# x turned by PE transposes in a stage of its own, a new first score pair, and finer tasks in the engines' orders

## The diff under test

- The identity is no longer part of the score matmul: a new stage `xr` transposes x into PSUM, and `sc` adds the scores into the same banks once the item's moments are read. `st0` waits for `xr` alone.
- Ten fills at the head instead of nine; fewer in the front's list and behind the last product.
- The first two score pairs are exchanged: the first has two full tiles (`EQUAL` is `[P, OWN, P, OWN]`).
- `tu` and `pv` are split in halves; `mk` (mask into PSUM) parts from `e`, `xt` from `ff`, `m2` and `cn` from `op`, `em` from `es`, `ri` from `dn`.
- GpSimd builds the mask later, behind the loop's first sums, and the deviation is the variance times its inverse root instead of a power.

```diff
 
-TILES = [[(0, P, 0, P)], [(1, P, 0, OWN), (5, 0, OWN, OWN)], [(0, 0, 0, P)], [(1, 0, 0, P)], [(2, 0, 0, P)],
+TILES = [[(0, 0, 0, P)], [(1, 0, 0, P)], [(0, P, 0, P)], [(1, P, 0, OWN), (5, 0, OWN, OWN)], [(2, 0, 0, P)],
          [(3, 0, 0, P)], [(4, 0, 0, OWN), (6, 0, OWN, OWN)], [(7, 0, 0, OWN)]]
 NT = len(TILES)
 ROWS_OF = [sum(n for _, _, _, n in parts) for parts in TILES]
 
 PAIRS = NT // 2
...
 
 
...
-ORDER_PE = [("fill", 1), ("sw", 0), ("sb", 0), ("sc", 0), ("fill", 1), ("mix", 0), ("sc", 1), ("kv", 0), ("sc", 2),
-            ("pt", 0), ("x1", 0), ("fill", 1), ("fill", 1), ("fill", 1), ("fill", 1), ("fill", 1), ("fill", 1),
-            ("sc", 3), ("pt", 1), ("nt", 0), ("x1", 1), ("vp", 0), ("pt", 2), ("kp", 0), ("x1", 2), ("pt", 3),
-            ("nt", 1), ("x1", 3), ("qp", 0), ("kp", 1), ("nt", 2), ("nt", 3), ("vp", 1), ("kp", 2), ("kp", 3)]
-ORDER_DVE = [("sw", 0), ("sb", 0), ("st0", 0), ("mix", 0), ("as", 0), ("st0", 1), ("pn", 0), ("st0", 2), ("as", 1),
-             ("st1", 0), ("pn", 1), ("no", 0), ("st0", 3), ("as", 2), ("st1", 1), ("pn", 2), ("as", 3), ("pn", 3),
-             ("no", 1), ("st1", 2), ("st1", 3), ("no", 2), ("vo", 0), ("no", 3), ("vo", 1)]
...
-ORDER_POOL = [("r0", 0), ("r0", 1), ("r0", 2), ("r1", 0), ("r0", 3), ("ma", 0), ("r1", 1), ("kb", 0), ("r1", 2),
-              ("r1", 3), ("gr", 0), ("wf", 0), ("kb", 1), ("rw", 0), ("rw", 1), ("xo", 0), ("lp", 0), ("rw", 2),
-              ("xo", 1), ("rw", 3), ("lp", 1)]
-LOOP_PE = [("fill", 1), ("sc", 0), ("vp", 2), ("vp", 3), ("tu", 0), ("sc", 1), ("tu", 1), ("rr", 0), ("wf", 1),
-           ("pv", 0), ("tu", 2), ("sc", 2), ("rr", 1), ("tu", 3), ("pv", 1), ("tu", 4), ("op", 0), ("sc", 3),
-           ("tu", 5), ("rr", 2), ("zT", 0), ("pv", 2), ("tu", 6), ("e", 0, 0), ("e", 0, 1), ("tu", 7), ("rr", 3),
-           ("op", 1), ("pv", 3), ("tt", 0, 0), ("oz", 1), ("tt", 0, 1), ("rx", 0, 0), ("tp", 0, 0), ("tp", 0, 1),
-           ("zT", 1), ("rx", 0, 1), ("e", 1, 0), ("e", 1, 1), ("wt", 0, 0), ("fill", 1), ("wt", 0, 1), ("tt", 1, 0),
-           ("ff", 0), ("rx", 1, 0), ("tt", 1, 1), ("tp", 1, 0), ("rx", 1, 1), ("tp", 1, 1), ("wt", 1, 0),
-           ("wt", 1, 1), ("ff", 1), ("fill", 1), ("fill", 1), ("fill", 1), ("fill", 1), ("fill", 1), ("fill", 1),
-           ("fill", 1), ("fill", 1), ("fill", 1)]
-LOOP_DVE = [("mx", 0), ("mx", 1), ("vo", 2), ("tu", 0), ("rc", 0), ("vo", 3), ("mx", 2), ("tu", 1), ("mx", 3),
-            ("rc", 1), ("at", 0), ("tu", 2), ("mx", 4), ("tu", 3), ("mx", 5), ("wf", 0), ("at", 1), ("tu", 4),
-            ("rc", 2), ("op", 0), ("mx", 6), ("tu", 5), ("mx", 7), ("at", 2), ("rc", 3), ("tu", 6), ("e", 0, 0),
-            ("tu", 7), ("e", 0, 1), ("dn", 0, 0), ("at", 3), ("oh", 1), ("dn", 0, 1), ("op", 1), ("n1", 0, 0),
-            ("n1", 0, 1), ("e", 1, 0), ("e", 1, 1), ("uT", 0), ("dn", 1, 0), ("dn", 1, 1), ("n1", 1, 0),
-            ("n1", 1, 1), ("x3", 0), ("uT", 1), ("x3", 1), ("ff", 0), ("ff", 1)]
...
+ORDER_PE = [("xr", 0), ("sw", 0), ("fill", 1), ("xr", 1), ("sc", 0), ("sb", 0), ("fill", 1), ("fill", 1), ("xr", 2),
+            ("mix", 0), ("sc", 1), ("kv", 0), ("pt", 0), ("x1", 0), ("sc", 2), ("pt", 1), ("fill", 1), ("fill", 1),
+            ("x1", 1), ("xr", 3), ("nt", 0), ("sc", 3), ("pt", 2), ("kp", 0), ("vp", 0), ("pt", 3), ("nt", 1),
+            ("x1", 2), ("x1", 3), ("qp", 0), ("vp", 1), ("nt", 2), ("nt", 3), ("kp", 1), ("kp", 2), ("kp", 3)]
+ORDER_DVE = [("sw", 0), ("st0", 0), ("st0", 1), ("sb", 0), ("as", 0), ("mix", 0), ("pn", 0), ("as", 1), ("st0", 2),
+             ("pn", 1), ("st1", 0), ("as", 2), ("no", 0), ("st0", 3), ("pn", 2), ("st1", 1), ("as", 3), ("no", 1),
+             ("pn", 3), ("st1", 2), ("st1", 3), ("vo", 0), ("no", 2), ("no", 3), ("vo", 1)]
...
+ORDER_POOL = [("r0", 0), ("r0", 1), ("r0", 2), ("r1", 0), ("r0", 3), ("r1", 1), ("wf", 0), ("gr", 0), ("r1", 2),
+              ("r1", 3), ("xo", 0), ("kb", 0), ("xo", 1), ("rw", 0), ("rw", 1), ("ma", 0), ("rw", 2), ("kb", 1),
+              ("rw", 3), ("lp", 0), ("lp", 1)]
+LOOP_PE = [("fill", 1), ("sc", 0), ("vp", 2), ("vp", 3), ("fill", 1), ("tu", 0, 0), ("tu", 0, 1), ("sc", 1),
+           ("rr", 0), ("tu", 1, 0), ("wf", 1), ("tu", 1, 1), ("pv", 0, 0), ("tu", 2, 0), ("tu", 2, 1), ("pv", 0, 1),
+           ("sc", 2), ("tu", 3, 0), ("rr", 1), ("tu", 3, 1), ("pv", 1, 0), ("pv", 1, 1), ("tu", 4, 0), ("tu", 4, 1),
+           ("op", 0), ("sc", 3), ("rr", 2), ("tu", 5, 0), ("tu", 5, 1), ("zT", 0), ("pv", 2, 0), ("pv", 2, 1),
+           ("tu", 6, 0), ("mk", 0, 0), ("tu", 6, 1), ("e", 0, 0), ("mk", 0, 1), ("tu", 7, 0), ("e", 0, 1),
+           ("tu", 7, 1), ("rr", 3), ("op", 1), ("pv", 3, 0), ("pv", 3, 1), ("tt", 0, 0), ("oz", 1), ("tt", 0, 1),
+           ("tp", 0, 0), ("rx", 0, 0), ("tp", 0, 1), ("zT", 1), ("mk", 1, 0), ("rx", 0, 1), ("e", 1, 0),
+           ("mk", 1, 1), ("fill", 1), ("e", 1, 1), ("fill", 1), ("wt", 0, 0), ("wt", 0, 1), ("tt", 1, 0),
+           ("tt", 1, 1), ("tp", 1, 0), ("rx", 1, 0), ("fill", 1), ("rx", 1, 1), ("tp", 1, 1), ("wt", 1, 0),
+           ("wt", 1, 1), ("fill", 1), ("xt", 0), ("xt", 1), ("ff", 0), ("ff", 1), ("fill", 1), ("fill", 1),
+           ("fill", 1), ("fill", 1)]
+LOOP_DVE = [("mx", 0), ("mx", 1), ("vo", 2), ("vo", 3), ("tu", 0), ("rc", 0), ("mx", 2), ("mx", 3), ("tu", 1),
+            ("tu", 2), ("at", 0), ("rc", 1), ("wf", 0), ("mx", 4), ("tu", 3), ("mx", 5), ("at", 1), ("tu", 4),
+            ("rc", 2), ("op", 0), ("m2", 0), ("cn", 0), ("mx", 6), ("tu", 5), ("mx", 7), ("at", 2), ("tu", 6),
+            ("rc", 3), ("em", 0, 0), ("em", 0, 1), ("es", 0, 0), ("tu", 7), ("es", 0, 1), ("dn", 0, 0), ("at", 3),
+            ("dn", 0, 1), ("oh", 1), ("ri", 0, 0), ("op", 1), ("m2", 1), ("cn", 1), ("n1", 0, 0), ("ri", 0, 1),
+            ("n1", 0, 1), ("em", 1, 0), ("es", 1, 0), ("em", 1, 1), ("es", 1, 1), ("dn", 1, 0), ("ri", 1, 0),
+            ("dn", 1, 1), ("ri", 1, 1), ("n1", 1, 0), ("uT", 0), ("n1", 1, 1), ("uT", 1), ("x3", 0), ("x3", 1),
+            ("ff", 0), ("ff", 1)]
...
-            far = score_rhs[:, 2 * XW - P:2 * XW]
-            select(far, [[-1, P]], 0, 1, ALU.not_equal, 1.0).then_inc(ident_ready, 1)
...
                 power(rstd_y[:, :], ve_y[:, :], OWN_TILES).then_inc(ry_done, 1)
-                pool.wait_ge(half_ready, 2)
-                pool.tensor_tensor(dev1[:, :], ve1[:, 0], half_pos[:, :], ALU.pow).then_inc(dev_done, 1)
+                pool.wait_ge(rs1_done, 1)
+                pool.tensor_tensor(dev1[:, :], ve1[:, 0], rstd1[:, 0], ALU.mult).then_inc(dev_done, 1)
...
                     dve.tensor_copy(score_b[:, :], PS[:, SB_BANK, 0:NK]).then_inc(sb_sb, 1)
                 elif name == "st0":
-                    dve.wait_ge(s0_ps, i + 1)
+                    dve.wait_ge(xr_ps, i + 1)
                     moments(lambda j: x_region(i, j), stats, mv, IT * i, IT, st_done, mv_done, IT * i)
                     dve.tensor_scalar(ve[:, i], mv[:, IT * i:IT * i + IT, 1], EPS, None, ALU.add).then_inc(ve_done, 1)
                 elif name == "as":
...
+                elif name == "xr":
...
                     if i == 0:
+                        pe.wait_ge(ident_ready, 1)
+                    elif i == 2:
+
                         pe.wait_ge(sw_sb, 1)
                     elif i == 3:
 
@@ -887,8 +900,17 @@
                         pe.wait_ge(key_sb, 1)
                     for j in range(IT):
                         for c in range(C):
-                            mm = pe.matmul(PS[:, x_bank(i, j), c * P:c * P + XW], xT[:, i, c, j * P:(j + 1) * P],
-                                           score_rhs[:, c * XW:(c + 1) * XW], start=(c == 0), stop=False, skip_group_check=True)
+                            mm = pe.matmul(x_region(i, j)[:, c], xT[:, i, c, j * P:(j + 1) * P], ident, is_transpose=True,
+                                           start=(c == 0), stop=False, skip_group_check=True)
+                    mm.then_inc(xr_ps, 1)
+                elif name == "sc":
+
+                    pe.wait_ge(sw_sb, 1)
+                    pe.wait_ge(mv_done, IT * (i + 1))
+                    for j in range(IT):
+                        for c in range(C):
+                            mm = pe.matmul(PS[:, x_bank(i, j), P:P + NK], xT[:, i, c, j * P:(j + 1) * P],
+                                           score_rhs[:, P + c * SCW:P + c * SCW + NK], start=False, stop=False, skip_group_check=True)
                     mm.then_inc(s0_ps, 1)
                 elif name == "pt":
...
 
-            def tile_turned(t):
+            def tile_turned(t, half):
                 m = ROWS_OF[t]
                 pe.wait_ge(p_ready, t + 1)
                 if t == 0:
                     pe.wait_ge(nT_sb, ITEMS)
-                for k in range(T):
-                    half, at = divmod(k, T // 2)
-                    if t and at == 0:
-                        pe.wait_ge((pt_first, pt_second)[half], t)
+                else:
+                    pe.wait_ge((pt_first, pt_second)[half], t)
```

(114 more changed lines are left out.)

## What the kernel has to compute

```python
# layer 0: attention on the context, no separate value projection
q = norm(x) @ W.T + b;  x = x + softmax(q @ ctx.T) @ ctx
# layer 0, second block: full self attention over 1024 rows, 8 heads of 32.
# Segment e of four sees only the first 256 >> e columns of the normed x.
y = norm(x);  q, k, v = nested projections of norm(y) * norm_w + norm_b
x = x + (y + attention(q, k, v) @ o_w (nested) + o_b)
# layer 1: 16 heads of 16 on the context, masked
x = x + attention(norm(x) @ Wq, ctx @ Wk, ctx @ Wv, mask) @ Wo.T + bo
# layer 1, second block: linear, plus the sum of 64-column groups @ disha
y = norm(x);  x = x + y @ weight.T + pooled(y) @ disha
```

## Where the time went without the edit

| what | before |
| --- | --- |
| median of 3 runs (lowest to highest) | 85.0 us (84.8 to 85.07) |
| profiled execution: its time, its span | 85.12 us, 83.3 us |
| spans of the eight cores | 81.8 to 83.3 us |
| granted TensorE clock | 1.00 on every core |
| busy: TensorE, VectorE, ScalarE, GpSimd | 74.7, 53.7, 40.6, 26.0 us |
| TensorE busy between 5 and 35 us | 28.62 us of 30 |
| VectorE busy between 5 and 35 us | 17.22 us of 30 |
| chain that ended last, by engine | TensorE 66%, VectorE 18%, ScalarE 8% |
| fills (L841) | 28, 9 of them behind the last product |

### One profiled run, no edit

How to read it: one execution, slowest core, us unless ns; L and a number is a source line. 1 busy time by engine, 2 the same in 40 slices (tenths; PEclk the granted TensorE clock), 3 DMA queues, 4 the chain that set the end, 5 groups by cost and what they waited for, 6 DMA issues and landing times.

```text
span 83.3 us, 1692 instructions; the slowest of 8 cores (81.8 to 83.3 us)
## 1 busy us (share of the span) xinstructions
PE 74.7 (90%) x609; PEld 51.2 (61%) x609; DVE 53.7 (64%) x147; ACT 40.6 (49%) x102; POOL 26.0 (31%) x60
## 2 busy tenths in 40 slices
PE   4999999799799999789699978977999999989793
PEld 1369798577297986426467547456677564756650
DVE  1120279879939641107699389898699975995670
ACT  1511005236756877611938857449755344375220
POOL 6950031441997699500010150075100020000220
DMA  1988977783100012000000000000000000000003
GB/s 28 275 128 281 348 140 69 214 345 55 9 5 13 0 33 65 0 0 0 0 0 8 0 4 0 8 0 0 0 0 8 0 0 0 0 0 0 8 0 125
DMA packets 3927, 4.52 MB, mean 54 GB/s; under 512 B 1778, under 2 KB 2895, under 8 KB 3919
## 3 DMA queue, kind: packets, MB, share of 16 engines
q1 hardware_dynamic: 3631, 4.33, 20.1%
q10 hardware_dynamic: 288, 0.09, 0.7%
HBM read 3.87 MB, written 0.26 MB: 50 GB/s over the span
## 4 chain that ended last, share of the span: by engine, by line
PE 66%; DVE 18%; ACT 8%; issue 4%; POOL 1%; DVEq 0%
PE PS L841 8%; DVE neg_max L582 7%; PE PS L890 6%; PE PS L849 4%; PE PS L996 4%; PE PS L1019 4%; PE PS L983 4%; PE PS L904 3%; ACT probs L776 3%; PE PS L1099 3%; PE PS L1075 3%; PE PS L944 3%; DVE probsT L600 2%; PE PS L1084 2%; PE PS L1138 2%
## 5 line engine op out<-in xcount | busy, mean ns | idle before, releaser
L386 POOL TENSOR_TENSOR rstd<-ve,half_neg 128x2 f32<-128x2 f32 (+1 forms) x12 | 7.9, 659 | 35.2 <-DVE ve L686 24.5
L582 DVE TENSOR_REDUCE neg_max<-PS 128x1 f32<-128x1024 f32 (+1 forms) x8 | 9.7, 1217 | 4.7 <-PE PS L983 4.7
L776 ACT ACTIVATE probs<-PS,neg_max 128x1024 f32<-128x1024 f32 (+1 forms) x8 | 8.9, 1114 | 4.9 <-DVE neg_max L582 4.9
L841 PE MATMUL PS<-warm 128*128 128x512 bf16 x28 | 9.2, 469 | 2.2 <-DVE warm L506 1.2
L512 DVE BATCH_NORM_STATS2 stats<-PS 128x6 f32<-128x256 f32 x18 | 6.9, 422 | 3.0 <-PE PS L890 1.5
L996 PE MATMUL PS<-score_rhs,probs 128*128 128x128 f32 (+1 forms) x64 | 8.2, 271 | 0.6 <-ACT probs L776 0.6
L996 PEld LDWEIGHTS PS<-score_rhs,probs 128*128 128x128 f32 (+1 forms) x64 | 6.7, 140 | 3.3 <-issue 1.8
L841 PEld LDWEIGHTS PS<-warm 128*128 128x128 bf16 x28 | 3.1, 114 | 6.4 <-issue 2.2
L785 ACT ACTIVATE probsT<-PS 128x512 f32<-128x512 f32 (+1 forms) x8 | 4.5, 564 | 4.5 <-PE PS L996 4.5
L890 PE MATMUL PS<-score_rhs,xT 128*128 128x206 f32 x32 | 6.4, 343 | 0.1
L1019 PE MATMUL PS<-probsT,values 128*32 128x64 f32 (+1 forms) x160 | 4.4, 249 | 1.7 <-DVE probsT L600 1.6
(11 more groups left out here) (134 smaller groups left out, 148.9 us busy)
## 6 DMA issues: line engine op xcount, KB each, us to landing
xT<-in_xT SPq DMA_DIRECT2D x4, 256.0 KB, 5.4
w_qkv<-in_w_qkv SPq DMA_DIRECT2D x1, 832.0 KB, 9.6
w_o<-in_w_o SPq DMA_DIRECT2D x1, 512.0 KB, 12.0
w_out<-in_w_out SPq DMA_DIRECT2D x1, 512.0 KB, 12.4
w<-in_w SPq DMA_DIRECT2D x1, 256.0 KB, 3.1
out<-res SPq DMA_DIRECT2D x2, 128.0 KB, 1.7
qT<-qT SPq DMA_DIRECT2D x1, 144.0 KB, 2.4
v_b<-in_v_b SPq DMA_DIRECT2D x1, 128.0 KB, 9.4
```

The costliest lines, as they stand in the source:

```text
L386: return pool.tensor_tensor(dst, src, half_neg[:, 0:n], ALU.pow)
L582: dve.tensor_reduce(neg_max[0:m, t:t + 1], PS[0:m, s_banks(t), :].rearrange("p b k -> p (b k)"), X_AXIS, ALU.max, negate=True).then_inc(s_ ...
L776: act.activation(probs[0:m, t % 4, :], PS[0:m, s_banks(t), :].rearrange("p b k -> p (b k)"), ACT.Exp, bias=neg_max[0:m, t:t + 1], accum_ou ...
L841: pe.matmul(PS[:, bank, :], warm[:, 0:P], warm[:, :], start=True, stop=True)
```

## On the chip

New time over old: 0.9868, so faster.

| | before | changed |
| --- | --- | --- |
| first comparison: median (lowest to highest) | 84.98 us (84.8 to 85.07) | 84.0 us (83.5 to 85.24) |
| ratio, 95% interval | | 0.9868 (0.9821 to 0.9914) |
| second comparison, same kernels, another chip | 85.0 us (84.76 to 85.12) | 83.44 us (83.43 to 85.36) |
| ratio, 95% interval | | 0.9821 (0.9807 to 0.9836) |

What follows compares the result with a forecast made beforehand. TensorE's own queue, busy for 90% of the span, was taken to bound the kernel. Gains of 1.8 + 0.5 + 0.3 + 0.4 = 3.0 us gave 82.0 from 85.0, taken as 82.5 us for possible new waits, range 80.8 to 84.4.

Steps and rivals of the forecast that it cites:

- the front's term: Stretch ahead of the loop: shorter TensorE work, two fills fewer and an earlier VectorE start, taken as 1.8 us gained.
- the exchange of pairs: First two score pairs: the first falls from 1.95 to about 1.14 us, the second grows as much; 0.5 us net gained.
- the mask and the product: GpSimd's mask and the product for the deviation: said to lie off the path, with no gain counted.
- The work saved: Front, TensorE: an item's scores and transposes fall from 1.64 to 1.35 us, 0.29 less, 1.2 us for four.
- The idle time: Front: the first item's moments need only its transposes, so an assembly about 2 us earlier can close part of it.
- The first assembly of scores: Front: starts at 12.18 us before the change and should start about 2 us earlier.
- VectorE's old backlog: Second score pair: VectorE was still busy when its scores were ready, so its growth was not fully charged; 0.5 us net.
- Finer tasks: Finer turns and two maxima back to back: may give 0.3 us.
- The tail: First output's two steps, 0.44 and 0.87 us, move behind the last uT, mostly hidden there: 0.4 us gained.
- The forecast's way to a slower kernel: Scores' wait for moments stalls TensorE in front, both final 0.87 us products stand open: about 86 us; slower 0.10.

## Looking back

### Why the prediction was right in its direction and wrong in its size

The forecast was 82.5 us from 85.0; measured were 84.0 and, in a second comparison, 83.44 us. Faster was right. The step that failed is the front's term: 1.8 us were forecast, and the mean core gained 0.8 us, of which 0.3 us did not reach the time. With it failed the exchange of pairs, 0.5 us forecast and nothing measured.

**The main cause of the measured outcome.** The changed kernel gains 0.78 us in the loop (from its first fill to VectorE's last product), on every core alike, and 0.8 us in the front on the mean of the eight cores (0.3 to 0.8 us by single profiles). Together that is 1.59 us of the mean core's span, from 82.66 to 81.07 us. The time exceeds the slowest core's span by 0.33 us more than before, which leaves about 1.3 us, between the measured 1.0 and 1.6.

The loop's part hangs on the place of one task in GpSimd's list. The new TensorE list asks for the third pair's wide reciprocals one turn earlier. With the power for the first output's norm put back ahead of them, and nothing else changed, TensorE waits 1.35 us for them; in the kernel before it waited 0.35 us, and in the changed one it does not wait. That wait costs 0.57 of the loop's 0.78 us on every core, and another 1.3 us on cores whose granted clock fell to 0.50 behind it. The kernel then took 85.12 us beside 85.03 us for the kernel before, although its mean core was still 0.9 us ahead. So the order of this list is a condition of the gain. What it would give with the old TensorE list was not tried; the 0.35 us that TensorE waited there is all that this wait cost it. The forecast looked in GpSimd's list only at the mask and the product and called them off the path. That holds for both, as no wait of TensorE is put down to them, but the order of the list was on it.

**The front: 1.8 us forecast, 0.8 us measured on the mean core.** Four things make the difference.

- The work saved was over-sized. The forecast took 0.55 us for an item's four transposes and 0.80 us for its four score products, in place of 1.64 us for the fused matmuls, and so saved 1.2 us over four items. At the full rate the four items' transposes and scores take 5.60 us of TensorE's chain (0.44 or 0.45 each for transposes; 0.85, 1.04, 0.85 and 1.09 for scores) where the fused matmuls took 6.03 (1.64, 1.59, 1.40 and 1.40; the timeline has 1.56 for each of the last two, of which 0.16 overlaps the instruction before). That is 0.4 us. The 0.55 us was too high, the 0.80 us too low, and the single row of 1.64 us did not stand for all four items.
- The idle time did not close as forecast. The first assembly of scores was to start 2 us earlier. On cores at the full rate that wait for nothing it starts 4.3 us behind the last fill at the head instead of 5.67 us, 1.4 us earlier; on the mean core of a profile it starts at 10.56 instead of 11.26 us, 0.7 us earlier. The 12.18 us from which the forecast started belongs to a core whose first products ran at the lower clock level.
- Where nothing disturbs it, the new front is worth 1.2 us. From the last fill at the head to the loop, a core that neither waited for x nor ran at the lower level took 28.03 us, and its like before 29.22 to 29.25 us. Of this 0.4 is matmuls, 0.43 two fills, and the rest of 0.3 to 0.4 idle time.
- The new head gives part of it back. It puts transposes of x first, and x lands late. On five of eight cores of the changed kernel's first profile TensorE waited 0.22 to 0.68 us ahead of them, and on four of its second 0.19 to 0.82 us. With the first two items reading data that had landed long before, the mean core's span fell from 81.07 to 80.53 us, so this wait reaches the end. A further 0.33 us is lost outside the cores' spans, in every kernel with the new front (2.10 to 2.16 us between the slowest core's span and the time) and not in the kernel before (1.77 us) or with the old front and the new loop (1.78 us). What that is stays open.

**The clock at the head.** The first fills run at the 1.2 GHz level, 0.44 us each. In a later stretch a fill takes 0.22 us. The ten fills took 3.70 to 4.45 us on different cores of one execution, so the rate rises at a time that the program does not set. Where it rises late, the first real work is done at half the rate: four transposes in 1.11 us instead of 0.44. This was so before as well (1.83 us instead of 1.01 for the first products on two of eight cores). The Trainium skill, page "TensorE: Matmul & The Clock Gate", section "What's actually happening", describes the same: the array begins throttled, activity releases it, and the moment shifts from run to run. This trace agrees, by the 0.44 and 0.22 us of a fill and by the spread of 3.70 to 4.45 us. The metric is the slowest of eight cores. A head without any wait for x gained 0.5 us on the mean core and 0.17 us in time, and its slowest core was one whose rate rose last. The profile's granted clock said 1.00 through all of this; the durations are what tells. The same page, section "Seeing it yourself", warns that the recorded clock events are not fully reliable, and here the trace bears that out.

**The exchange of pairs: 0.5 us forecast, nothing measured.** The first maximum does start 0.77 us earlier (1.54 instead of 2.31 us behind the loop's first fill). But with the old order of pairs and everything else new the loop took 44.17 us, and with the new order 44.18. The second pair's scores grow by the same 0.8 us and stand in the open: its maxima start 7.17 us behind the fill with the old order and 7.18 with the new. The forecast had credited VectorE's old backlog as cover, and in the new lists VectorE waits there, 1.23 us.

**Finer tasks: 0.3 us forecast, 0.5 us measured**, by the point where the second chunk's energies are done (37.42 us behind the loop's first fill before, 36.88 us after). Among it is the split of the value products: before, the second pair's stood 0.90 us until VectorE's copy had ended; now their first half begins with ScalarE's half, 14.19 instead of 14.64 us behind the fill. That part was read from the traces and not run by itself. The whole 0.5 us needs GpSimd's new order: with the power alone put back, the energies are done at 37.46 us on the cores at full clock, no earlier than before.

**The tail: 0.4 us forecast, 0.26 us measured.** The last uT starts 1.0 us earlier against the loop's first fill (41.44 instead of 42.45 us), of which 0.5 us is this stage's. From there to the last product it takes 2.74 us instead of 2.51, since both products of 0.87 us now end last. The forecast's way to a slower kernel had both products in the open at the end; that much of it was real.

**Not settled.** Why the two comparisons differ (0.9868 and 0.9821) isn't shown; x's arrival and the clock's rise vary from execution to execution, and the intervals overlap. What the 0.33 us outside the spans is, and why the same pause was followed by a lower clock in one kernel and not in another, stays open. Halved turns, halved value products and the other split tasks were not run one by one.

### What to carry to other kernels

Cut both traces at an instruction that every core has, and compare stretch by stretch on all cores: a stretch that has one length on all eight cores can be compared to a few hundredths of a microsecond, while the time of the slowest core hides such a gain behind data that land late. Where the cores differ, compare the mean core over several executions, and keep the time apart from the spans: here they moved by different amounts. When several engines work through fixed lists, price a change of order by who waits at the next meeting point, on every engine whose list is touched, even one that is busy for only 31% of the span. An operation made shorter at the front of a pair is lost if its partner grows by as much before the next common wait.

### What the runs showed of the hardware that was not expected

- A pause of 1.35 us in TensorE's work was followed on three of eight cores by a granted clock of 0.50, and on the other five by none. It cost those cores 1.3 us, more than twice the 0.57 us that the pause itself cost. In a kernel that differs in its front, the same pause of 1.38 us was followed by no fall in four executions of eight cores.
- Behind the warm-up the same four transposes took 0.44 us or 1.11 us on different cores of one execution, with a granted clock of 1.00 in the record for both.
- The second item of x, 256 KB asked for at about 2.6 us, was waited for until 9.31 us on one core, while on another core of the same execution it was there when its transposes began at 7.21 us.
- Two kernels whose slowest core's span differed by 1.87 us (83.22 and 81.35 us, means over 11 and 4 executions) differed by 1.56 us in time.
